# A router's bias moved from TensorE to VectorE, and a first group routed ahead of the next group's values

## What was changed

In the second routing the bias is loaded, repeated over the partitions, as eight columns; the copy of the logits out of PSUM becomes a sum with it, and the bias products go. In the last routing VectorE, in its first turn, chooses and ranks the first group before it takes the second group's values and statistics; ScalarE correspondingly answers the first group (its sigmoid) before its part of the second group's values. TensorE's and GpSimd's orders stay as they are, and so do the later turns.

```diff
@@ Top1Softmax
-        self.reset8 = self.reset
+        self.reset8, self.bias = self.reset, arena.take(8)
...
-        c.link(nc.vector.tensor_copy(self.logit, psum))
+        c.link(nc.vector.tensor_tensor(v3(self.logit), v3(psum), self.bias.unsqueeze(1).to_broadcast([P, self.group, 8]),
+                                       ALU.add))
@@ stage_experts, load
+            if has_bias:
+                s.dma_start(router.bias, d[f"{tag}_bias"]).then_inc(w_in, 16)
             if own_scores:
-                s.dma_start(router.bias, d[f"{tag}_bias"]).then_inc(w_in, 16)
                 s.dma_start(router.reset8, d["reset"][:, 0:GB * 8]).then_inc(w_in, 16)
@@ TensorE, score
-                    ins = nc.tensor.matmul(out, xT[:, b * P:(b + 1) * P], gate_w, start=True, stop=router_bias is None)
-                    if router_bias:
-                        ins = nc.tensor.matmul(out, core.ones_row, core.bias[router_bias], start=False, stop=True)
+                    ins = nc.tensor.matmul(out, xT[:, b * P:(b + 1) * P], gate_w, start=True, stop=True)
@@ ScalarE
-            turn(0, first_of_all=True)
+            if before:
+                first["act_parts"][0](a, 1)
+                score(0)
+                answer(0)
+                first["act_parts"][1](a, 1)
+                stage_rows(0, first_of_all=True)
+            else:
+                turn(0, first_of_all=True)
@@ VectorE
             spread(0)
-            for g in range(0, GR - 1):
+            if before:
+                first["dve_parts"][0](v, 1)
+                normalise(0)
+                route(0)
+                first["dve_parts"][1](v, 1)
+                spread(1)
+            for g in range(1 if before else 0, GR - 1):
                 if before:
                     first["dve_parts"][0](v, g + 1)
                 normalise(g)
```

More of the change, by code:

```diff
@@ L1763, in act, with stage_experts @@
         nc.scalar.activation(self.logit, psum, ACT.Sigmoid).then_inc(self.answered.sem, 1)
-def stage_experts(tag, make_router, experts, top_k, shared, width, rows, quads, router_bias=None, before=None, group=GB):
+def stage_experts(tag, make_router, experts, top_k, shared, width, rows, quads, before=None, group=GB):
     TILES = -(-(B * P * top_k + experts * (P - 1)) // P)
@@ L1802, in stage @@
         own_scores = isinstance(router, GroupedTop8)
+        has_bias = own_scores or isinstance(router, Top1Softmax)
         down = arena.take(E * tiles * P)
@@ L1954, in sp @@
                         .then_inc(ga[i].sem, 16)
-        loads = 16 * (8 if own_scores else 6)
+        loads = 16 * (6 + has_bias + own_scores)
         logits = bank[7][:, 0:N]
@@ L2488, in stage_experts @@
     return stage
-BIAS_ROWS = {"a0_v": P, "a0_out": P, "ffn0": P, "a1_kv": 2 * P, "a1_off": 80, "a1_out": P, "router2": 8}
+BIAS_ROWS = {"a0_v": P, "a0_out": P, "ffn0": P, "a1_kv": 2 * P, "a1_off": 80, "a1_out": P}
 CONSTS = {"ident": P, "ones_row": P, "ones_row_cut": P, "head_mask": H, "neg_half": B,
@@ L2609, in lay_out @@
              "a1_kv": [a["L1_xattn_bk"], a["L1_xattn_bv"]], "a1_off": [a["L1_xattn_boff"].reshape(H, 5).T.reshape(-1)],
-             "a1_out": [a["L1_xattn_bo"]], "router2": [a["L2_ffn_router_b"]]}
+             "a1_out": [a["L1_xattn_bo"]]}
     rows[0] = np.concatenate([v for n in BIAS_ROWS for v in parts[n]])
@@ L2662, in lay_out @@
     out["m3_gate"] = a["L3_ffn_gate_w"].T
+    out["m2_bias"] = np.broadcast_to(a["L2_ffn_router_b"], (P, 8))
     out["m3_bias"] = np.broadcast_to(a["L3_ffn_gate_bias"], (P, 64))
@@ L2668 @@
           stage_experts("m1", Top2Softmax, 8, 2, 1, 192, 96, 6, group=8), stage_attention2,
-          stage_experts("m2", Top1Softmax, 8, 1, 0, 512, P, 10, "router2", group=8),
+          stage_experts("m2", Top1Softmax, 8, 1, 0, 512, P, 10, group=8),
           stage_experts("m3", GroupedTop8, 64, 8, 2, 88, 88, 8, before=attention3)]
```

## The program it belongs to

```python
def _L2_ffn_ref(hidden_states, router_w, router_b, w1, w2):   # 8 experts, one per token
    logits = x @ router_w + router_b
    route = jax.nn.softmax(logits, axis=1)
    max_prob, max_ind = jnp.max(route, axis=1), jnp.argmax(route, axis=1)
    ...
def _L3_xattn_ref(query, documents, Wq, bq, Wk, bk):
    weights = jax.nn.softmax(jnp.einsum('bqe,bne->bqn', q, k), axis=-1)
    return jnp.einsum('bqn,bnd->bqd', weights, documents)
...
def _route(x, gate_w, gate_bias):                             # 64 experts, eight per token
    scores = jax.nn.sigmoid(x @ gate_w.T)
    ...  # the best 4 of 8 groups of experts, then the best 8 experts in them
...
x = x + _L2_ffn_ref(_layernorm(x), ...)
x = x + _L3_xattn_ref(_layernorm(x), ctx_1024, ...)
x = x + _L3_ffn_ref(_layernorm(x), ...)
```

## The kernel as it stood

| what | us |
|---|---|
| median of three runs | 2917.44 |
| the profiled execution, its time | 2911.52 |
| its span | 2909.7 |
| TensorE, VectorE, ScalarE, GpSimd busy | 1996.3, 1587.1, 926.5, 1172.3 |
| second routing, first turning product of TensorE to the end of the last ranking, on the chain | 1711.99 to 1786 |
| last routing, first to last scatter | 2043.3 to 2393.4 |
| GpSimd's root for the second group of the last routing, at 2020.01 | 1.23 |

### One profiled run, no edit

One profiled execution on the slowest core, in us unless ns is written; L12 is line 12 of the kernel. 1 busy time (PEld: TensorE's weight loads), 2 busy tenths in 40 slices (PEclk: granted clock), 3 DMA queues, 4 the chain that ended last, 5 costly groups with the idle time before them and its releaser, 6 DMA issues.

```text
span 2909.7 us, 67644 instructions
## 1 busy us (share of the span) xinstructions
PE 1996.3 (69%) x21992; PEld 1611.6 (55%) x21993; DVE 1587.1 (55%) x4478; ACT 926.5 (32%) x2717; POOL 1172.3 (40%) x1231
## 2 busy tenths in 40 slices
PE   3999857887882795599999964955333275877760
PEld 2666647787772464377777753643222144766650
DVE  3666569999975334655555554445565651222225
ACT  2333212221222242356666621312222113444430
POOL 1000123333335444222222223221677763777771
PEclk9999868888885898599999975985555578898985
DMA  2000035665543122000000031112111333333326
GB/s 84 1 0 1 6 124 194 199 210 194 190 158 127 48 72 85 16 1 0 0 0 0 0 134 49 34 43 83 44 49 49 89 95 87 104 96 97 98 54 260
DMA packets 149020, 231.02 MB, mean 79 GB/s; under 512 B 32815, under 2 KB 109163, under 8 KB 147243
## 3 DMA queue, kind: packets, MB, share of 16 engines
q1 hardware_dynamic: 123747, 181.87, 19.8%
q0 software_dynamic: 25088, 46.59, 4.8%
HBM read 172.82 MB, written 60.02 MB: 80 GB/s over the span
## 4 chain that ended last, share of the span: by engine, by line
PE 39%; issue 19%; DVE 14%; POOL 14%; ACT 6%; DMA 4%; SPq 2%; DVEq 1%; POOLq 0%; ACTq 0%
POOL m_sorted_x L1985 8%; POOL m_y L2008 4%; ACT scratch L1435 3%; PE psum L2138 3%; PE psum L1324 2%; PE psum L2132 2%; PE psum L432 2%; PE psum L2158 2%; PE psum L1333 2%; PE psum L1349 2%; PE psum L453 2%; PE psum L1377 2%; PE psum L863 2%; DVE scratch L2477 2%; DVE scratch L1055 1%
## 5 line engine op out<-in xcount | busy, mean ns | idle before, releaser
L1985 POOL DMA_INDIRECT m_sorted_x<-scratch x352 | 342.7, 973 | 128.5 <-issue 103.7
L2454 DVE COPY scratch<-psum 88x512 f32<-88x512 f32 (+2 forms) x156 | 107.3, 688 | 419.6 <-PE psum L2145 414.1
L2008 POOL DMA_INDIRECT m_y<-xnT,scratch x224 | 220.2, 983 | 220.2 <-ACT xnT L2250 142.7
L863 PE MATMUL psum<-scratch 128*128 128x32 bf16 x7680 | 218.6, 179 | 69.7 <-issue 34.2
L1220 POOL TENSOR_TENSOR scratch<-scratch 128x1024 f32<-128x1024 f32 x64 | 121.4, 1897 | 351.9 <-DVE scratch L1268 351.9
L863 PEld LDWEIGHTS psum<-scratch 128*128 128x128 bf16 x7680 | 214.1, 97 | 79.9 <-issue 70.0
L2138 PE MATMUL psum<-scratch,xnT 128*128 x784 | 187.6, 384 | 89.1 <-issue 60.9
L2008 POOL DMA_INDIRECT m_y<-scratch x200 | 196.6, 983 | 95.8 <-issue 47.9
L1435 ACT ACTIVATE scratch<-psum,scratch 128x128 f32<-128x128 f32 x512 | 179.7, 376 | 136.1 <-DVE scratch L1261 136.1
L2138 PEld LDWEIGHTS psum<-scratch,xnT 128*128 128x128 f32 x784 | 134.8, 209 | 116.6 <-issue 106.6
L2158 PE MATMUL psum<-scratch 88*128 (+2 forms) x1248 | 174.2, 284 | 26.7 <-DVE scratch L2454 9.3
(11 more groups left out here) (334 smaller groups left out, 4901.3 us busy)
## 6 DMA issues: line engine op xcount, KB each, us to landing
scratch<-a_places SPq DMA_DIRECT2D x160, 512.0 KB, 6.4
scratch<-m_sorted_x SPq DMA_DIRECT2D x432, 65.0 KB, 1.8
scratch<-m_y SPq DMA_DIRECT2D x16, 1024.0 KB, 5.6
scratch<-in_m_up SPq DMA_DIRECT2D x1, 5808.0 KB
m_sorted_x<-scratch POOLq DMA_INDIRECT x352
m_sorted_x<-in_m_pad SPq DMA_DIRECT2D x83, 65.0 KB, 2.5
scratch<-scratch SPq DMA_DIRECT2D x32, 168.0 KB, 2.6
scratch<-in_ctx SPq DMA_DIRECT2D x2, 2048.0 KB, 12.0
```

The source lines that it names most:

```text
L863: ins = nc.tensor.matmul(sampled[c % 4][:, h * 4 * DH:(h + 1) * 4 * DH], hots[b % 2][:, at:at + P], k5[:, s, :, :, h * DH:(h + 1) * DH], s ...
L1985: nc.gpsimd.indirect_dma_start(out=sorted_x, out_offset=bass.IndirectOffsetOnAxis(ap=index[i][:, n:n + 1], axis=0), in_=staged[i][:, n * R ...
L2008: nc.gpsimd.indirect_dma_start(out=y_rows, out_offset=bass.IndirectOffsetOnAxis(ap=y_index[q][:, i:i + 1], axis=0), in_=ys[q % RING][:, i ...
L2454: nc.vector.tensor_copy(hTs[u % 2][0:rows], bank[6 + u % 2][0:rows, :]).then_inc(hc.sem, 1)
```

## Expected

It took a serial engine chain to bound the second routing and GpSimd's scatters the last. Saving 13.8 us less 1, so 12.8, plus 3 gave 16 us and a forecast of 2901.5 us, 8 in 10 between 2894 and 2909.

## On the chip

Run time went down by 0.56%.

| | before | after |
|---|---|---|
| median, nine runs each | 2920.24 us (2913.34 to 2929.42) | 2903.27 us (2896.14 to 2907.82) |
| ratio, 95% interval | | 0.9944 [0.9933, 0.9954] |
| span of the profiled execution | 2909.7 us | 2894.3 us |

What follows compares the result with a forecast made beforehand.

Steps and rivals of the forecast that it cites:

- the two stretches: Second routing and the last routing's start: 12.8 + 3 = 16 us to be saved together.
- 8 x 0.43 = 3.4 us per turn: Second routing: eight bias products of 0.43 us leave each turn's serial chain, saving 3.4 us per turn.
- The deduction of 1 us: Second routing: 1 us taken off the gain, as shorter turns may wait for staging behind scatters of two turns before.
- 13.8 us counted for the products: Second routing: removing the bias products from all four turns saves 13.8 us, before the deduction.
- 4.8 us, not 3: Last routing: choosing the first group earlier starts GpSimd's scatters sooner, counted as 3 us after part goes back.
- 1.2 were counted: Last routing: GpSimd takes the second group's root before the first group's scatter, its statistics now last; about 1.2 us go back.
- the start of choosing: Last routing's first turn: logits ready at 2010.6, then table load 1.28 us and sigmoid 0.4 us; choosing begins at about 2012.3.
- What paced the last routing: Last routing: GpSimd's 256 scatters run almost without gaps, 2043.3 to 2393.4 us, so the first one's start counts.
- The way to a slower kernel: Reordered first turn delays the second group, GpSimd runs dry, and staging clips the second routing: about 2925 us; no separate chance.

## Afterwards

### Why the prediction was right

It said 2901.5 us, 2894 to 2909, and the kernel took 2903.27. That the two lie so close is in part luck: the two stretches gave 18.0 us where the prediction counted 15.8, the other stretches of the profiled execution took 2.6 us longer, and the prediction counted from 2917.44 us, while the kernel before has a median of 2920.24 over nine runs, so that its gain of 15.9 us stands against 17.0.

**Main cause: 32 small products of TensorE left a serial chain.** In each of the second routing's four turns (one group of sequences each), TensorE, ScalarE and VectorE wait for each other in a ring, and eight bias products of 0.43 us stood in it. The prediction took off 8 x 0.43 = 3.4 us per turn, and counted nothing for the bias itself, as a sum of that shape on VectorE took the 0.23 us of the copy; the sum with the bias did take 0.23 us. The second routing shrank from 74.02 to 60.85 us, 13.2 us, and with this part of the change alone it took 60.83 us and the kernel 11 us less (ratio 0.9961). It is the place that counted, not TensorE's work or the engine that adds the bias: with all products kept on TensorE, but issued from the second turn on while it waited for the normalised group, those turns were as short (15.5 and 15.3 us against 18.6), and the routing took 62.82 us.
The Trainium skill's page "TensorE: Matmul & The Clock Gate", section "LDWEIGHTS (loading the stationary operand)", gives columns / 1.2 ns for loading the stationary operand, whatever its contraction dimension; from it 107 ns is the estimate for 128 columns. The trace agrees for bfloat16, whose weight load of 128 columns in this routing's ranking took 0.10 us. One bias product in float32, with 128 columns of weights and eight columns multiplied, took 0.43 us; no run here shows what makes up this price.

**The deduction of 1 us wasn't needed for the reason given.** The prediction feared that shorter turns would run into the staging of rows for the scatter, which waits for earlier scatters to land. The closest came in the second and third turns: in the second the staging's second half ended at 1742.88 us, and the normalisation that waits for it began at 1744.05, when VectorE was free; in the third it was 1758.20 and 1759.36. The slack of 1.2 us was enough. Of the 13.8 us counted for the products 13.2 came; what was lost, 0.3 us in the second turn and 0.1 us each in the third and fourth, was lost on VectorE (below).

**The last routing gained more than counted: 4.8 us, not 3.** The mechanism held: the first group is now chosen before the second group's values, and an earlier first scatter moves all that is behind it. With the new order alone the kernel took 2910.84 us (ratio 0.9980), though the bias products were still there. GpSimd's unchanged order did give something back, 1.0 us where 1.2 were counted: it takes the second group's root, whose statistics now come last, ahead of the first group's scatter. With the root moved behind four scatters the first one came 4.2 us sooner. The mis-sized term is the start of choosing. The prediction put table load and sigmoid one after the other behind the logits, 1.28 + 0.4 us, and so the first choice 5.5 us after the turning products began (2012.3 against 2006.77); it came after 4.1 us (1998.87 against 1994.74), because the load began at 1997.06, while the logits ended at 1998.22. That is 1.4 us of the 1.8 that the prediction missed; the rest lies at the root and in the second group's values and statistics, which took 3.2 us behind the choice where they took 3.5 ahead of it. The load itself is no surprise: the Trainium skill's page "ScalarE activation tables: per-element evaluation and per-set limits", section "What a function is on this engine", gives 1283 ns between functions of different sets, and the trace's 1.28 us agrees.

Some 0.3 us of the 4.8 go with TensorE's clock and not with the order. In the changed kernel, and in the one with the bias part alone, which has the old order, TensorE's granted clock was 1.00, the higher of its two levels (2.4 GHz), throughout these turning products, which took 1.01 us. In the kernel before and in the one with the bias products issued early, both in the old order, it was already falling to the lower level (1.2 GHz), a mean of 0.72 and 0.56, and the same products took 1.15 us. In the old order the first scatter came after 36.25 us with the higher clock and after 36.5 us with the falling one. Why the clock differed is not shown.

**What paced the last routing was told too simply.** The prediction let the scatters pace it to their end. They do so until the sixth of the eight groups has landed; then the last group's choice and ranking and 64 stores of padding end it, at 2396.3 us, while the last scatter starts at 2376.0. As that chain begins at a scatter's landing, the gain came through all the same: from the first scatter to the first tile of the experts it was 379.23 us before and 379.15 after, and with the new order alone that tile came 411.21 us after the first turning product, against 415.76 in the kernel before.

**The way to a slower kernel did not come about.** GpSimd did not run dry behind the first group: the first and last scatter lie 350 us apart before and after.

### What to carry to other kernels

Where engines wait for each other in a ring, price an instruction by its place in it: the same eight bias products cost 3.4 us per turn where they took turns with the logits, 2.0 us between turning and logits, and nothing in the time in which TensorE waited, and a sum in place of a copy added the bias for nothing (0.23 us either way). Where one engine paces a long stretch, ask when its first instruction can start, and read its own program order as well as that of its suppliers: here work was ready 4.3 us before the queue got to it, because a small instruction for the next group stood ahead. A table load that can begin before its input is ready need not be added to the path: here it began 1.2 us before the logits ended.

### What was not expected of the hardware

In the shortened turns a few small operations of VectorE took longer. In the second turn a 128x8 operation took 0.41 us where it takes 0.17 in the first, and a 128x64 product 0.29 where it takes 0.23:

```profile
1722.68 0.17 DVE L1638 TENSOR_SCALAR scratch<-scratch 128x8 f32<-128x8 f32 x1
...
1723.15 0.23 DVE L1641 TENSOR_TENSOR scratch<-scratch 128x64 f32<-128x64 f32 x1
...
1737.87 0.41 DVE L1638 TENSOR_SCALAR scratch<-scratch 128x8 f32<-128x8 f32 x1
...
1738.58 0.29 DVE L1641 TENSOR_TENSOR scratch<-scratch 128x64 f32<-128x64 f32 x1
```

This is the changed kernel; the kernel with the bias part alone shows 0.40 and 0.29 us at the same place, and the kernel before 0.17 and 0.23. In the changed kernel GpSimd was busy with a scatter from 1737.35 to 1738.33 and with the next from 1738.61, and in the kernel before it had no scatter under way there. That the scatter is the cause is argued from this coincidence and was not tested, and a scatter alone does not decide it: in the third and fourth turns of the changed kernel one was under way too, and the same operations took 0.20 and 0.29 us. It costs 0.3 us in the second turn and 0.1 us each in the third and fourth.
